# A graph kernel with a sorted edge list: how many of the list's scatters stand at each of three places

## The chip, the core and the metric

The kernel runs on one core of one Trainium2 chip. The metric is the device time of one execution in microseconds (us). TensorE is called PE here, VectorE DVE, ScalarE ACT, GpSimd POOL and SyncE SP. TensorE's granted clock is told as a share of 2.4 GHz, so 0.50 is 1.2 GHz.

## The reference

The input is a graph of 6250 nodes with 128 features each and 106,250 edges (src, dst), sorted by dst. Four graph layers follow each other, each as `x = x + layer(relu(layernorm(x)))`:

```
edge_index = jnp.stack([src, dst])
x = x + _L0_gnn_ref(relu(layernorm(x)), ...)   # hyperbolic layer: segment_sum(xt[s], r)
x = x + _L1_gnn_ref(relu(layernorm(x)), ...)   # attention over edges, then 25 spiking steps
x = x + _L2_gnn_ref(relu(layernorm(x)), ...)   # 4 edge types: segment_sum by dst, and by src
x = x + _L3_gnn_ref(relu(layernorm(x)), ...)   # two GCN convolutions
```

Each `segment_sum` gathers one row per edge and adds it to a node. The second sum of L2 goes over the edges by src, so it needs the edges in another order than they come in. The kernel makes that order itself, as a list.

## The kernel before

A *walk* goes over 832 tiles of 128 edges each, four tiles to a chunk, 208 chunks. POOL issues an indirect DMA per tile (line 619) that brings 128 rows into GATHERED; DVE makes a one-hot matrix (line 1309 or 1315); PE multiplies the rows by it (line 730) into PSUM; DVE adds the result to the right block of 128 nodes (line 1332). A chunk whose edges reach into a second block needs one more one-hot, product and addition: 48 times in 208 chunks, so a walk has 256 additions. DVE makes each addition only when PE has signalled its last matmul on a semaphore (`sums`).

The order of the program is:

- Walk l0 (layer L0). Beside it DVE works out for each edge its place in the list (PLACE) and the two numbers to be put there (REC).
- The end of L0 and the normalisation and dense product of L1 (DVE, ACT and PE by turns in seven groups, `norm_groups`; ACT line 949 takes the transposed group from PSUM after PE line 713). The result goes to gat_tab in DRAM.
- The scores' walk g1: POOL gathers rows of gat_tab, SP stores them in order to gat_rows.
- A short stretch that finds each node's highest score, and then walk gb, which reads gat_rows back by SP's DMAs (line 564), so POOL gathers nothing in it. DVE weighs the rows (line 1705), ACT makes the exponentials (line 1040).
- The spikes: 25 steps in each of seven groups, on DVE, ACT and PE, straight-line code. Beside them the normalisation and the typed products of L2 are made; ACT (line 1065) puts them into GATHERED and SP stores them to typed_tab.
- Walk l2 (rows of typed_tab), then the list is read back (SP line 574), then walk l2b goes along the list, then walks l3a and l3b with their normalisations ahead.

The list is written to DRAM by 832 *scatters* (line 632): POOL issues an indirect DMA that writes 128 records of 8 bytes each to list_dram. They are in POOL's queue at three places, in the order of the program, and nothing but POOL's order sets when they run. They go in batches of 16 on two semaphores by turns, `listed_0` and `listed_1`; a batch waits until the batch before the last has landed:

```
            pool.wait_ge(placed, 1)
            scatter(range(EARLY))
            pool.wait_ge(s_stored, 16 * (NG + 1))
            walk("g1", gat_tab, XW, SRCI)
            scatter(range(EARLY, MIDDLE))
            pool.wait_ge(walks["gb"].added, NCH + 2)
            scatter(range(MIDDLE, NT))
```

The wait on `s_stored` is for gat_tab, that on `added` is for the last addition of walk gb, and behind the last line POOL waits for the typed stores and starts walk l2. The first part is called early here, the second middle, the third late.

Of the kernel before, what the change touches and what calls it, by code (L numbers as in the profile page):

```python
# [62 lines left out]
def program(nc, x, src, dst, etype, weight, w0, b0, w1, att_src, att_dst, b1,  # L63
# [34 lines left out]
    BUCKETS = NIT  # L98
    assert NB <= BUCKETS - 2
    BATCH = 16  # L100
    EARLY = 6 * BATCH
    MIDDLE = EARLY + 21 * BATCH
    assert NT % (2 * BATCH) == 0
    NBP = NB + 1
    NP3 = 3
# [15 lines left out]
    with ctx:  # L121
# [471 lines left out]
        def _(pool):  # L593
# [18 lines left out]
            def walk(name, table, width, rows, rows_at=G3):  # L612

                wk = walks[name]
                for c in range(NCH):
                    u = c % RING
                    pool.wait_ge(wk.free, c + 1)
                    for t in range(CT):
                        pool.indirect_dma_start(out=rows_at[:, u * CT + t, 0:width], out_offset=None, in_=table,  # L619
                                                in_offset=bass.IndirectOffsetOnAxis(  # L620
                                                    ap=rows[:, c * CT + t:c * CT + t + 1], axis=0),
                                                ).then_inc(wk.gathered[u], 16)
# [3 lines left out]
            def scatter(tiles):  # L626

                for t in tiles:
                    turn, k = divmod(t // BATCH, 2)
                    if t % BATCH == 0 and turn:  # L630
                        pool.wait_ge(listed[k], turn * (16 * BATCH))
                    pool.indirect_dma_start(out=list_dram,  # L632
                                            out_offset=bass.IndirectOffsetOnAxis(ap=PLACE[:, t:t + 1], axis=0),
                                            in_=REC[:, 2 * t:2 * t + 2], in_offset=None).then_inc(listed[k], 16)
# [9 lines that stand above are left out]
# [1210 lines left out]
```

## Time and profile before

| | us |
|---|---|
| median of 3 runs | 9876.37 (9863.92 to 9920.45) |
| the profiled execution, its own time | 9882.75 |
| span of the profile, first to last instruction | 9881.0 |
| early scatters, first to last | 1492.8 to 1633.5 |
| walk g1, first to last gather of POOL | 1661.4 to 2929.8 |
| middle scatters, first to last | 2931.0 to 3378.9 |
| walk gb, first to last addition | 3051.3 to 4012.3 |
| late scatters, first to last | 4012.9 to 4621.4 |
| walk l2, first gather of POOL | 4622.6 |

The stages follow each other, so a stage's length counts in full, and the busy share of an engine over the whole span says little about any one of them. Times in a timeline are from the span's start.

### The profile page before, as it was taken

To read this page: it belongs to the slowest core of one execution; us is meant where nothing else is said; L and a number is where in the kernel's file an instruction comes from. 1 tells how busy PE (TensorE), PEld (TensorE's weight loads), DVE (VectorE), ACT (ScalarE), POOL (GpSimd) and SP (SyncE) were. 2 spreads that over 40 slices of the span, in tenths; PEclk is the share of its full clock that TensorE was granted. 3 is DMA by queue.
4 is the path that set the end of the run, shared out by engine and by line. 5 is a ranking of instruction groups with operands and counts; after the bars stand their busy time and mean duration, and the time that the engine had idled before them with its cause. 6 is when DMAs were issued, how large, how long until landed. Compare 5 with 4: busy or idle time off the path is not lost. (4 is left out here: it accounts for less than half of the span.)

```text
span 9881.0 us, 80823 instructions
## 1 busy us (share of the span) xinstructions
PE 3242.5 (33%) x13790; PEld 2496.4 (25%) x13791; DVE 3400.4 (34%) x7346; ACT 1148.4 (12%) x1948; POOL 5817.3 (59%) x5837
## 2 busy tenths in 40 slices
PE   1344441000001266442444433233333333333332
PEld 1333331000001155211333320000233333333332
DVE  5334554000002155893222223333322222422224
ACT  1000002222220011572000000000100000100000
POOL 0666776666667500677666666666556665455563
PEclk6555555555555566565656555555555555555555
DMA  1211111444430133011222222222211111111111
GB/s 33 55 44 44 45 44 48 109 109 109 111 97 15 26 86 84 26 31 35 60 62 61 63 60 68 68 67 67 61 41 43 43 43 41 43 41 41 40 42 40
DMA packets 348608, 555.47 MB, mean 56 GB/s; under 512 B 121171, under 2 KB 200871, under 8 KB 348511
## 3 DMA queue, kind: packets, MB, share of 16 engines
q0 software_dynamic: 199680, 357.35, 14.9%
q1 hardware_dynamic: 148831, 197.20, 6.6%
q14 instruction: 82, 0.67, 0.0%
q8 instruction: 15, 0.25, 0.0%
HBM read 448.57 MB, written 105.56 MB: 56 GB/s over the span
## 5 line engine op out<-in xcount | busy, mean ns | idle before, releaser
L730 PE MATMUL PS<-GATHERED,OH 128*128 128x128 f32 (+2 forms) x9216 | 2280.7, 426 | 4022.9 <-DVE OH L1315 1220.5
L619 POOL DMA_INDIRECT GATHERED<-row_tab,SRCI x2496 | 2455.1, 984 | 1773.7 <-issue 743.0
L730 PEld LDWEIGHTS PS<-GATHERED,OH 128*128 128x128 f32 (+1 forms) x9216 | 1824.0, 291 | 4531.6 <-issue 2305.2
L632 POOL DMA_INDIRECT list_dram<-REC,PLACE x832 | 939.0, 1129 | 894.6 <-DVE ACC L1332 632.8
L619 POOL DMA_INDIRECT GATHERED<-gat_tab,SRCI x832 | 785.9, 945 | 510.3 <-issue 244.3
L619 POOL DMA_INDIRECT GATHERED<-typed_tab,KEYF x832 | 816.8, 982 | 398.1 <-issue 253.6
L619 POOL DMA_INDIRECT GATHERED<-typed_b_tab,PLACE x832 | 813.6, 978 | 402.9 <-issue 242.1
L1315 DVE TENSOR_SCALAR OH<-IOTA,DSTF,WF 128x128 f32 x2048 | 598.9, 359 | 624.5 <-issue 599.5
L730 PE MATMUL PS<-T,OH 128*128 128x132 f32 x2048 | 438.1, 389 | 542.7 <-issue 285.7
L1332 DVE TENSOR_TENSOR T<-T,PS 128x128 f32 x512 | 146.3, 286 | 1282.0 <-remote 813.1
L730 PEld LDWEIGHTS PS<-T,OH 128*128 128x128 f32 x2048 | 394.5, 288 | 586.4 <-issue 509.3
L1332 DVE TENSOR_TENSOR ACC<-ACC,PS 128x129 f32 (+1 forms) x512 | 147.9, 289 | 1037.4 <-remote 533.5
L1309 DVE TENSOR_TENSOR OH<-IOTA,DSTF 128x512 f32 (+1 forms) x512 | 353.3, 690 | 131.5 <-issue 117.6
L787 PE MATMUL PS<-AMP,EQ 128*128 x832 | 60.4, 177 | 1027.9 <-ACT EQ L1006 743.2
L1332 DVE TENSOR_TENSOR X<-X,PS 128x128 f32 x256 | 73.4, 287 | 869.5 <-remote 479.6
L1309 DVE TENSOR_TENSOR OH<-IOTA,REC 128x512 bf16 (+1 forms) x256 | 177.7, 694 | 517.9 <-issue 516.7
L1622 DVE TENSOR_REDUCE EX<-PS 128x48 f32 x208 | 43.2, 208 | 908.4 <-issue 528.5
L928 ACT ACTIVATE H<-T,DINV 128x128 f32<-128x128 f32 x98 | 29.9, 394 | 2625.3 <-DVEq L1825 2625.3
L787 PEld LDWEIGHTS PS<-AMP,EQ 128*128 128x128 bf16 x832 | 38.3, 107 | 1049.1 <-issue 1049.1
L1002 ACT ACTIVATE SCR<-ROWI,SM 128x512 bf16<-128x512 int16 x208 | 150.0, 721 | 760.9 <-issue 715.1
L866 PE MATMUL PS<-ACC,WSB 128*128 128x448 bf16 x350 | 144.9, 514 | 283.2 <-ACT ACC L1045 283.2
L1309 DVE TENSOR_TENSOR OH<-IOTA,SM 128x512 f32 (+1 forms) x256 | 177.6, 694 | 123.7 <-issue 121.0
(268 smaller groups left out, 3394.8 us busy)
## 6 DMA issues: line engine op xcount, KB each, us to landing
gat_rows<-GATHERED SPq DMA_DIRECT2D x208, 264.0 KB
GATHERED<-gat_rows SPq DMA_DIRECT2D x208, 264.0 KB
GATHERED<-row_tab,SRCI POOLq DMA_INDIRECT x2496
ROWI<-dst_rows SPq DMA_DIRECT2D x208, 128.0 KB
typed_b_tab<-ACC SPq DMA_DIRECT2D x49, 384.0 KB
list_dram<-REC,PLACE POOLq DMA_INDIRECT x832
GATHERED<-gat_tab,SRCI POOLq DMA_INDIRECT x832
GATHERED<-typed_tab,KEYF POOLq DMA_INDIRECT x832
```

The costliest lines, as they stand in the source:

```text
L619: pool.indirect_dma_start(out=rows_at[:, u * CT + t, 0:width], out_offset=None, in_=table, in_offset=bass.IndirectOffsetOnAxis(ap=rows[:, ...
L632: pool.indirect_dma_start(out=list_dram, out_offset=bass.IndirectOffsetOnAxis(ap=PLACE[:, t:t + 1], axis=0), in_=REC[:, 2 * t:2 * t + 2], ...
L730: last = mm(bank(p)[:, 0:r.shape[1]], onehot(p, t, 1, onehots_), r, start=(t == 0), stop=(t == CT - 1))
L787: last = mm(bank(k)[:, t * AW:(t + 1) * AW], onehots_[:, t * P:(t + 1) * P], AMP[:, bass.ds(b * AW, AW)], start=True, stop=True)
L866: last = mm(SPIKES[:, k, :], IDB, SPK[t % 2][:, k * (GB * D // 2):(k + 1) * (GB * D // 2)], start=(t == 0), stop=(t == LIF_T - 1))
L928: last = nc.scalar.activation(H3[:, b, :], T3[:, b, :], ACT.Copy, scale=DINV[:, b:b + 1])
L1002: nc.scalar.activation(SCRB[:, CE:2 * CE], ROWI[:, u * CE:(u + 1) * CE], ACT.Abs, bias=NODE[:, bass.ds(first, 1)], scale=float(FAR)).then_ ...
L1309: return v.tensor_tensor(onehot(p, 0, CT, of).rearrange("p (t w) -> p t w", t=CT), IOTA[:, bass.ds(b * P, P)].rearrange("p (o w) -> p o w" ...
L1315: last = v.tensor_scalar(onehot(p, t), IOTA[:, bass.ds(b * P, P)], DSTF[:, bass.ds(c * CT + t, 1)], weights[:, bass.ds(c * CT + t, 1)], AL ...
L1332: return v.tensor_tensor(dest, dest, bank(p)[:, 0:F], ALU.add)
L1622: return v.tensor_reduce(o, bank(k)[:, 0:n * NP3].rearrange("p (t i k) -> p t k i", t=CT, i=NP3), axis=AX.X, op=ALU.add)
```

## The change

Two constants are changed: the scatters are split 64, 480 and 288 in place of 96, 336 and 400. Their number, their order and the batches of 16 stay.

```
--- before.py
+++ after.py
@@ -98,8 +98,8 @@
     BUCKETS = NIT
     assert NB <= BUCKETS - 2
     BATCH = 16
-    EARLY = 6 * BATCH
-    MIDDLE = EARLY + 21 * BATCH
+    EARLY = 4 * BATCH
+    MIDDLE = EARLY + 30 * BATCH
     assert NT % (2 * BATCH) == 0
     NBP = NB + 1
     NP3 = 3
```

PE, DVE, ACT and SP run the same instructions in the same order as before; only POOL's queue differs. At the first place, between walk l0 and walk g1, POOL's queue was, with what each row waits for in brackets:

```order
L632 DMA list_dram<-REC,PLACE 106496x2 [waits placed]
L632 DMA list_dram<-REC,PLACE 106496x2 x31
L632 DMA list_dram<-REC,PLACE 106496x2 [waits listed_0]
L632 DMA list_dram<-REC,PLACE 106496x2 x15
L632 DMA list_dram<-REC,PLACE 106496x2 [waits listed_1]
L632 DMA list_dram<-REC,PLACE 106496x2 x15
L632 DMA list_dram<-REC,PLACE 106496x2 [waits listed_0]
L632 DMA list_dram<-REC,PLACE 106496x2 x15
L632 DMA list_dram<-REC,PLACE 106496x2 [waits listed_1]
L632 DMA list_dram<-REC,PLACE 106496x2 x15
L619 DMA GATHERED<-gat_tab,SRCI 128x132 [waits free_g1,s_stored]
```

and with the change it is:

```order
L632 DMA list_dram<-REC,PLACE 106496x2 [waits placed]
L632 DMA list_dram<-REC,PLACE 106496x2 x31
L632 DMA list_dram<-REC,PLACE 106496x2 [waits listed_0]
L632 DMA list_dram<-REC,PLACE 106496x2 x15
L632 DMA list_dram<-REC,PLACE 106496x2 [waits listed_1]
L632 DMA list_dram<-REC,PLACE 106496x2 x15
L619 DMA GATHERED<-gat_tab,SRCI 128x132 [waits free_g1,s_stored]
```

Two batches have gone from ahead of the gathers of g1. At the second place POOL waits for the end of walk gb (`added_gb`); in the kernel before, 21 batches stood ahead of this wait and 25 behind it:

```order
L632 DMA list_dram<-REC,PLACE 106496x2 [waits listed_0]
L632 DMA list_dram<-REC,PLACE 106496x2 x15
L632 DMA list_dram<-REC,PLACE 106496x2 [waits listed_1,added_gb]
L632 DMA list_dram<-REC,PLACE 106496x2 x15
L632 DMA list_dram<-REC,PLACE 106496x2 [waits listed_0]
```

With the change 30 batches stand ahead of it and 18 behind it, and the wait falls on the other semaphore's turn:

```order
L632 DMA list_dram<-REC,PLACE 106496x2 [waits listed_1]
L632 DMA list_dram<-REC,PLACE 106496x2 x15
L632 DMA list_dram<-REC,PLACE 106496x2 [waits listed_0,added_gb]
L632 DMA list_dram<-REC,PLACE 106496x2 x15
L632 DMA list_dram<-REC,PLACE 106496x2 [waits listed_1]
```

So nine batches moved from behind the end of walk gb to beside it: two that had been early and seven that had been late, the numbers being counted in the list's order.

## Rows read from the trace of the kernel before

**Rows 1.** The page's head: the span, and each engine's busy time (share) and instructions.
```profile
span 9881.0 us, 80823 instructions
PE 3242.5 (33%) x13790; PEld 2496.4 (25%) x13791; DVE 3400.4 (34%) x7346; ACT 1148.4 (12%) x1948; POOL 5817.3 (59%) x5837
```

**Rows 2.** POOL's scatters by stretch: count, min/median/max ns, first and last start.
```profile
L632 POOL DMA_INDIRECT list_dram<-REC,PLACE x64: 965/969/7180, 1492.8 to 1591.2; - x64
...
L632 POOL DMA_INDIRECT list_dram<-REC,PLACE x336: 965/969/4138, 2931.0 to 3378.9; - x168
...
L632 POOL DMA_INDIRECT list_dram<-REC,PLACE x241: 965/969/1442, 3046.0 to 3357.6; - x121
...
L632 POOL DMA_INDIRECT list_dram<-REC,PLACE x288: 965/1301/7244, 4012.9 to 4468.9; - x144
```

**Rows 3.** POOL in order of time: start, us, instruction, [idle ahead <-what ended it].
```profile
1633.52 0.97 POOL L632 DMA_INDIRECT list_dram<-REC,PLACE  x1 [0.30 <-issue]
1661.41 0.99 POOL L619 DMA_INDIRECT GATHERED<-gat_tab,SRCI  x1 [26.92 <-DMA gat_tab<-ACC]
...
3378.86 1.21 POOL L632 DMA_INDIRECT list_dram<-REC,PLACE  x1 [0.90 <-issue]
4012.91 0.97 POOL L632 DMA_INDIRECT list_dram<-REC,PLACE  x1 [632.84 <-DVE ACC L1332]
...
4622.62 0.99 POOL L619 DMA_INDIRECT GATHERED<-typed_tab,KEYF  x1 [0.30 <-issue]
```

**Rows 4.** DVE's additions of walk gb in two stretches (columns as in Rows 2).
```profile
L1332 DVE TENSOR_TENSOR ACC<-ACC,PS x16: 291/292/293, 3062.4 to 3396.3; 128x132 f32 x16
...
L1332 DVE TENSOR_TENSOR ACC<-ACC,PS x240: 283/291/294, 3396.3 to 4012.3; 128x132 f32 x120
```

**Rows 5.** Two stretches of walk gb: engines' busy us (count), granted clock, DMA.
```profile
3300.00:3350.00 50.00, 2.10 (x8) 1.82 (x8) 3.37 (x6) 0.43 (x2) 38.11 (x40) 0.50 0.06 12
...
3450.00:3500.00 50.00, 33.44 (x152) 30.20 (x152) 27.03 (x52) 7.08 (x18) 0.00 (x0) 0.64 0.28 78
```

**Rows 6.** Walk gb in order of time, with scatters beside it and behind them.
```profile
3062.38 0.29 DVE L1332 TENSOR_TENSOR ACC<-ACC,PS 128x132 f32 x1 [8.73 <-issue]
...
3064.47 2.10 PE L730 MATMUL PS<-T,OH 128*128 128x132 f32 x8 [8.58 <-DVE OH L1309]
3084.08 0.29 DVE L1332 TENSOR_TENSOR ACC<-ACC,PS 128x132 f32 x1 [19.75 <-remote]
...
3405.48 0.29 DVE L1332 TENSOR_TENSOR ACC<-ACC,PS 128x132 f32 x1 [7.21 <-remote]
```

**Rows 7.** The dense groups of L1, with early scatters beside them, in order of time.
```profile
1594.89 0.92 ACT L949 ACTIVATE ROWI<-PS 128x896 f32<-128x896 f32 x1 [3.08 <-PE PS L713]
...
1619.44 1.70 PE L713 MATMUL PS<-IDENT,H 128*128 128x128 f32 x7
1638.27 0.92 ACT L949 ACTIVATE ROWI<-PS 128x896 f32<-128x896 f32 x1 [20.25 <-remote]
...
1653.21 0.92 ACT L949 ACTIVATE ROWI<-PS 128x896 f32<-128x896 f32 x1 [1.70 <-PE PS L713]
```

**Rows 8.** The same dense groups ahead of walk l3a, no scatters beside them.
```profile
7074.21 0.92 ACT L949 ACTIVATE ROWI<-PS 128x896 f32<-128x896 f32 x1 [3.08 <-PE PS L713]
...
7103.64 0.92 ACT L949 ACTIVATE ROWI<-PS 128x896 f32<-128x896 f32 x1 [0.88 <-PE PS L713]
7104.45 3.94 ACT L969 ACTIVATE T<-PS,DINV 128x128 f32<-128x128 f32 x14
7111.61 0.94 POOL L619 DMA_INDIRECT GATHERED<-row_tab,SRCI  x1 [57.91 <-DMA row_tab<-T]
```

**Rows 9.** ACT's last three typed blocks, at the end of the spikes, in order of time.
```profile
4523.31 0.60 ACT L1065 ACTIVATE GATHERED<-PS 128x512 f32<-128x512 f32 x1 [0.36 <-issue]
4526.44 0.60 ACT L1065 ACTIVATE GATHERED<-PS 128x512 f32<-128x512 f32 x1 [2.53 <-PE PS L856]
4528.57 0.60 ACT L1065 ACTIVATE GATHERED<-PS 128x512 f32<-128x512 f32 x1 [1.53 <-remote]
```

More of the change, by code:

```diff
@@ L100, in program @@
     BATCH = 16
-    EARLY = 6 * BATCH
-    MIDDLE = EARLY + 21 * BATCH
+    EARLY = 4 * BATCH
+    MIDDLE = EARLY + 30 * BATCH
     assert NT % (2 * BATCH) == 0
```

## The prediction

> **What bounds the kernel now.** The page's head comes first [rows 1]: no engine is busy for more than 59% of the 9881.0 us, so the length is made of stages that follow each other, each with a limit of its own, and the change can only act in the stages beside which scatters stand. Next come the scatters by stretch [rows 2] and POOL in order of time [rows 3]. The reader is to see in them where POOL itself holds a stage up. Ahead of walk g1 it does not: the last early scatter starts at 1633.52, and then POOL sits idle for 26.92 us until gat_tab has landed. Beside walk gb it does not either: behind the last middle scatter at 3378.86 it waits 632.84 us for the walk's last addition. At the end of the spikes it does: the first gather of walk l2 starts at 4622.62, 0.30 us behind the last of the late scatters, which is the work it was queued behind.
>
> Then I read how the work beside the scatters goes. Walk gb makes 16 additions from 3062.4 to 3396.3, that is one per 333.9 / 15 = 22.26 us, while POOL issues scatters, and 240 from 3396.3 to 4012.3, one per 616.0 / 239 = 2.58 us, when it has stopped [rows 4]. The stretches say that nothing is busy in the slow part but POOL: PE 2.10 us of 50, DVE 3.37, DMA share 0.06, against 33.44, 27.03 and 0.28 later [rows 5]. The timeline says what it waits for. PE ends its matmuls at 3064.47 + 2.10 = 3066.57, and DVE makes the addition that waits only for their signal at 3084.08, 17.5 us later [rows 6]. So a signal from PE takes 17.5 us to be seen while scatters are in full flow. One addition still comes late behind the last scatter (7.21 us idle ahead of 3405.48), and then the pace is free.
>
> The same stands in the early part: PE ends at 1619.44 + 1.70 = 1621.14, ACT goes on at 1638.27, 17.1 us later and 4.75 us behind the start of the last early scatter [rows 7]. At 1594.89, by contrast, ACT had no such delay. There the long DVE operations just before it had held POOL back: 64 scatters took from 1492.8 to 1591.2, that is 1.56 us each [rows 2]. Beside the spikes POOL is held back in the same way (456.0 us for 287 steps, 1.59 us each), and beside the walk it is not (311.6 us for 240 steps, 1.30 us each) [rows 2]. I take the delay to build up only where POOL issues at its full 1.3 us.
>
> **The change, part by part.** Three places, three terms.
>
> *Early, 96 to 64.* The last early scatter starts now at 1591.2 instead of 1633.5. Its issuing time buys nothing, since POOL waits for gat_tab anyway. What is bought is the delay of PE's signals. From the first to the last transposed group ACT takes 1653.21 - 1594.89 = 58.32 us [rows 7]; the same seven groups ahead of walk l3a, with no scatter beside them, take 7103.64 - 7074.21 = 29.43 us [rows 8]. The ends of both agree: 8.20 us from the last group to the first gather in the one [rows 3, 7], 7.97 us in the other [rows 8]. So this term is 29.43 - 58.32 = -28.9 us, and g1 starts near 1632.5. Bounds: -31 from spread between the two dense shapes, -17 if only the one long wait goes. DVE, ACT and SP do the same work as before and have the cover they have in rows 8.
>
> *Middle, 336 to 480.* Start and pace are those of now: the first of them follows the last gather of g1, and the final chunks of the scores, the highest scores and the first chunks of gb meet the same scatters as before. 144 more scatters at 1.298 us are 187 us more of the slow pace. In them the walk makes 187 / 22.26 = 8.4 additions that it no longer has to make at 2.58 us: 21.7 us back. Net +165.3 us on the end of gb, and so on the start of the spikes. Bounds: at the shortest step seen, 0.97 + 0.30 = 1.27 us [rows 3], the 144 take 183 us and give 183 - 21 = +162; at the whole middle part's pace, 447.9 us for 335 steps, 1.337 us each [rows 2], they give 192.5 - 22.3 = +170.
>
> *Late, 400 to 288.* The 288th late scatter starts at 4468.9, 456 us behind the first [rows 2]. The last typed block leaves ACT at 4528.57 + 0.60 = 4529.17 [rows 9], so with 288 scatters POOL is done 60 us before the data that walk l2 gathers exists. What comes last then is the typed store. A store of this kind took from ACT's end at 7104.45 + 3.94 = 7108.39 to the first gather at 7111.61, 3.2 us [rows 8]; so l2 can start at 4532.4 in old time, 90.2 us sooner than 4622.62. The last two blocks also waited 2.53 and 1.53 us for PE where the one before had 0.36 [rows 9]; with no scatter beside them up to 3.4 us more goes. I take -92; bounds -88 (the list's read-back by SP now runs beside the last store) and -95. The spikes themselves do not get shorter: their steps are DVE's work, and no delay shows beside POOL's slower issue.
>
> Nothing is added to the waits: each batch keeps its wait, and the wait for gb's end has only scatters behind it, on which nobody waits before the typed stores are through. Walks l2, l2b, l3a and l3b are not touched.
>
> Sum: -28.9 + 165.3 - 92 = +44 us. On the profiled execution's 9882.75 that is 9927; this execution was 6.4 us above the median of 9876.37, so against the median I say 9920. About 0.5%, 49 us, is what a measurement of this kernel can tell from no change (its three runs lie 57 us apart), and +44 us, or 0.45%, stands just inside.
>
> One rule of the Trainium skill speaks against the middle term: its page "SBUF — State Buffer", section "Who interferes with whom", says that a DMA never contends with a compute engine. By that rule, the nine batches beside walk gb would cost nothing; that is the first rival below. The trace does not agree so far: no engine's work is lengthened, but a signal between two engines comes 17.5 us late.
>
> **The rivals.**
>
> *Faster: the slow pace belongs to the walk's beginning, not to the scatters.* Then the first 17 additions of gb are slow whatever POOL does, the 144 scatters cost nothing, the early groups gain nothing, and only the late term is left: 9876 - 92 = 9784. It decides if the pace goes up at about 3396 minus the shift, with scatters still running. For it: in the trace the slow pace meets the walk's start. Against it: the pace changes within 27 us of the last scatter, and ACT's long wait ends 4.75 us behind the last early one [rows 3, 6, 7]. Chance 0.04.
>
> *Slower: the early gain does not come.* The 64 scatters that remain leave a backlog which delays PE's signals in the groups behind 1594.89 anyway. The sum is then +73 us, 9949. For it: one addition was still late 26.6 us behind the last middle scatter [rows 3, 6]. Against it: at 1594.89, 3.7 us behind the start of the 64th scatter, ACT saw PE's signal at once. Chance 0.08.
>
> *Slower: walk l2 starts later than the typed store allows*, because the list's read-back or another wait takes POOL's place. With half of the late term the sum is +90 us, 9966. For it: SP's next step, the read-back, moves to just behind the last store. Against it: it reads the same bytes beside the first gathers of l2 today without a pause. Chance 0.04.
>
> *The change does nothing that can be seen* cannot be, with 187 us of scatters moved beside a walk that crawls under them, unless its terms cancel, and that is nearly the forecast.
>
> **How the numbers follow.** My forecast has the chance 0.84, and its own range is 9890 to 9950: the terms' bounds add up to +36 (-31 + 162 - 95) and +65 (-17 + 170 - 88), that is 9912 to 9941, and the median of a few runs may lie some 10 to 20 us off on either side. In it the time falls above 9925.8, the 0.5% line, with about 0.30 and below with 0.54. With both slower rivals, slower by over 0.5% has 0.42; within 0.5% has 0.54; faster 0.04. The range 9885 to 9955 takes in the forecast's own and the first slower rival; what it leaves out is the rest of the rivals and some noise.
>
> **What would show each step.** In the profile after: 64 scatters ahead of 1592, ACT's seven groups of L1 29 to 31 us apart from first to last, g1's first gather near 1632; some 25 additions of gb at 22 us in place of 16, and the free pace only behind the last middle scatter, 187 us later in the stage; the first gather of l2 idle until the typed store lands, some 60 us behind the last late scatter. I am wrong if the additions speed up while scatters still run, if ACT still waits some 17 us in the dense groups of L1, or if POOL's idle time ahead of l2 ends on something else than the typed store.

## The result and the profile after

The changed kernel takes 9942.56 us (median of 14 runs, 9906.45 to 9974.61), the kernel before 9887.71 us beside it (14 runs, 9863.92 to 9920.45). The ratio is 1.005, 95% interval 1.0036 to 1.0065: a little slower. The prediction was 9920 us, worked out as 44 us above a median that stood at 9876.37. The profiled executions are 36.0 us apart (spans 9917.0 and 9881.0 us), the medians 54.9 us; the profiled execution of the change took 9918.71 us, 24 below its median, that of the kernel before 9882.75, 5 below.

The profile's head after, which answers to [rows 1]: the busy times are what they were.

```profile
span 9917.0 us, 80823 instructions
...
PE 3218.2 (32%) x13790; PEld 2472.1 (25%) x13791; DVE 3403.1 (34%) x7346; ACT 1148.7 (12%) x1948; POOL 5818.8 (59%) x5837
```

POOL's scatters after, by stretch, as in [rows 2]: the early 64, the middle 480, the part of the middle ones beside the slow additions up to 3329.2, those behind it, and the late 288.

```profile
L632 POOL DMA_INDIRECT list_dram<-REC,PLACE x64: 965/969/7078, 1490.8 to 1589.1; - x64
...
L632 POOL DMA_INDIRECT list_dram<-REC,PLACE x480: 963/969/4152, 2889.8 to 3537.7; - x160
...
L632 POOL DMA_INDIRECT list_dram<-REC,PLACE x244: 963/969/1427, 3013.4 to 3329.2; - x122
...
L632 POOL DMA_INDIRECT list_dram<-REC,PLACE x151: 965/969/1921, 3329.2 to 3537.7; - x151
...
L632 POOL DMA_INDIRECT list_dram<-REC,PLACE x288: 963/1300/6420, 4145.0 to 4599.5; - x144
```

POOL in order of time after, as in [rows 3]: the last early scatter, the first gather of g1, the last middle and first late scatter, the last late one, the first gather of l2.

```profile
1589.12 1.33 POOL L632 DMA_INDIRECT list_dram<-REC,PLACE  x1 [0.30 <-issue]
1629.49 0.99 POOL L619 DMA_INDIRECT GATHERED<-gat_tab,SRCI  x1 [39.04 <-DMA gat_tab<-ACC]
...
3537.69 0.97 POOL L632 DMA_INDIRECT list_dram<-REC,PLACE  x1 [0.30 <-issue]
...
4144.95 0.96 POOL L632 DMA_INDIRECT list_dram<-REC,PLACE  x1 [606.29 <-DVE ACC L1332]
...
4599.53 1.30 POOL L632 DMA_INDIRECT list_dram<-REC,PLACE  x1 [0.30 <-issue]
4660.43 1.20 POOL L619 DMA_INDIRECT GATHERED<-typed_tab,KEYF  x1 [59.60 <-DMA typed_tab<-GATHERED]
```

The reader is to see POOL's two waits for stores: it is idle for 39.04 us ahead of g1 (26.92 before) and for 59.60 us ahead of l2 (0.30 before, [rows 3]), where the idle time now ends on the typed store.

DVE's additions of walk gb after, in two stretches, as in [rows 4].

```profile
L1332 DVE TENSOR_TENSOR ACC<-ACC,PS x24: 291/292/293, 3046.7 to 3561.9; 128x132 f32 x24
...
L1332 DVE TENSOR_TENSOR ACC<-ACC,PS x230: 282/291/294, 3561.9 to 4144.4; 128x132 f32 x115
```

The slow step is (3561.9 - 3046.7) / 23 = 22.40 us, the free one (4144.4 - 3561.9) / 229 = 2.54 us, and the change from one to the other has moved with the last scatter, to 24 us behind it. The engines' busy time in three stretches of the walk (columns as in [rows 5]) shows the second stretch, free before, slow now:

```profile
3300.00:3350.00 50.00, 5.65 (x24) 5.21 (x24) 3.35 (x6) 1.71 (x3) 37.25 (x38) 0.53 0.06 12
3450.00:3500.00 50.00, 4.20 (x16) 3.64 (x16) 5.03 (x9) 0.65 (x3) 37.07 (x35) 0.50 0.08 17
3600.00:3650.00 50.00, 33.00 (x168) 29.39 (x168) 30.30 (x59) 8.60 (x21) 0.00 (x0) 0.73 0.34 92
```

ACT's first and last transposed group of L1 after, which answer to [rows 7], and its last two typed blocks, which answer to [rows 9]:

```profile
1591.51 0.92 ACT L949 ACTIVATE ROWI<-PS 128x896 f32<-128x896 f32 x1 [3.07 <-PE PS L713]
...
1621.56 0.92 ACT L949 ACTIVATE ROWI<-PS 128x896 f32<-128x896 f32 x1 [1.70 <-PE PS L713]
...
4656.35 0.60 ACT L1065 ACTIVATE GATHERED<-PS 128x512 f32<-128x512 f32 x1 [0.26 <-PE PS L856]
4657.31 0.60 ACT L1065 ACTIVATE GATHERED<-PS 128x512 f32<-128x512 f32 x1 [0.36 <-PE PS L856]
```

The seven groups take 1621.56 - 1591.51 = 30.05 us from first to last, where they took 58.32, and no wait of 20 us is left in them. The waits of 2.53 and 1.53 us of the last two typed blocks are gone as well.

So the 36.0 us between the two profiled executions are made up as follows. Each part runs from one start to the next, so they add up.

| part | before | after | difference | predicted |
|---|---|---|---|---|
| start to the first early scatter | 1492.8 | 1490.8 | -2.0 | 0 |
| from there to g1's first gather | 168.6 | 138.7 | -29.9 | -28.9 |
| g1's gathers, to the first middle scatter | 1269.6 | 1260.3 | -9.3 | 0 |
| from there to gb's last addition | 1081.3 | 1254.6 | +173.3 | +165.3 |
| from there to l2's first gather | 610.3 | 516.0 | -94.3 | -92 |
| from there to the end | 5258.4 | 5256.6 | -1.8 | 0 |

### The profile page after: what moved, and what is told of

The parts are those of the page before. It is cut to its first block and busy times, and to the rows that moved or that the text cites. A ratio compares the mean times of both kernels' runs of the same rounds, so it can differ in the third digit from the quotient of the medians.

```text
span 9917.0 us, 80823 instructions
## 1 busy us (share of the span) xinstructions
PE 3218.2 (32%) x13790; PEld 2472.1 (25%) x13791; DVE 3403.1 (34%) x7346; ACT 1148.7 (12%) x1948; POOL 5818.8 (59%) x5837
## 5 line engine op out<-in xcount | busy, mean ns | idle before, releaser
L928 ACT ACTIVATE H<-T,DINV 128x128 f32<-128x128 f32 x98 | 29.9, 394 | 2616.7 <-DVEq L1825 2616.7
```

## The experiments

Two questions had to be told apart. Is the slow pace of walk gb that of the scatters, or of the walk's beginning? And if it is the scatters: does PE's signal wait for scatters that have not landed yet, or is it POOL's issuing that holds it up, and at what pace? All edits are made in the kernel before, unless said otherwise. A run with one time was profiled once; the kernel before took 9874.74 to 9890.6 us (medians) beside the experiments.

**No scatter beside the walk.** The split is 96, 0 and 736.

```
-    MIDDLE = EARLY + 21 * BATCH
+    MIDDLE = EARLY + 0 * BATCH
```

> The split is 96, 0 and 736: no scatter stands beside walk gb. My theory (scatters in full flow make PE's signals late): all 256 additions of gb go at the free pace of about 2.6 us from the first on, so the walk takes some 660 us in place of 961; the 336 scatters that are now late cost 1.27 us each at the end of the spikes, 428 us; with some 40 us less in the end of the scores that is about +85 us on the kernel before, near 9970. Rival (the slow pace belongs to the walk's beginning): the first 17 additions are 22 us apart as before, and the time is near 10310.

It took 9991.34 us, beside 9890.6 of before. The additions of walk gb and the late scatters in it, by line:

```profile
L1332 DVE TENSOR_TENSOR ACC<-ACC,PS x256: 281/291/294, 3000.0 to 3650.5; 128x132 f32 x128
...
L632 POOL DMA_INDIRECT list_dram<-REC,PLACE x736: 963/970/6422, 3651.0 to 4691.4; - x184
```

All 256 additions go at 650.5 / 255 = 2.55 us from the very first. The slow pace is not that of the walk's beginning; it comes with the scatters. What the walk gains, 736 late scatters give back: they last to 4691.4, and the first gather of l2 follows at 4692.69.

**The early part kept.** The split is 96, 448 and 288, the change with its early term undone.

```
-    MIDDLE = EARLY + 21 * BATCH
+    MIDDLE = EARLY + 28 * BATCH
```

> The split is 96, 448 and 288: the early part as before, the late part as in the change. My theory: the seven dense groups of L1 take 58 us again from first to last (29 in the change), some 24 additions of gb are 22 us apart, walk l2 waits for the typed store; 7 batches at about +19 and -94 at the end give +35 to +42 us on the kernel before, near 9927. Rival (the early scatters have no part in the dense groups' length): the groups stay near 30 us.

It took 9936.43 us. Two of ACT's transposed groups of L1 in it wait as long as before or longer:

```profile
1602.22 0.92 ACT L949 ACTIVATE ROWI<-PS 128x896 f32<-128x896 f32 x1 [9.88 <-issue]
1633.77 0.92 ACT L949 ACTIVATE ROWI<-PS 128x896 f32<-128x896 f32 x1 [28.67 <-remote]
```

From its first early scatter (1488.1) to g1's first gather (1654.55) it takes 166.4 us, where the change took 138.7 and before 168.6. So the early gain belongs to the two batches taken from ahead of g1 and to nothing else. The other two terms stand here as well: from the first middle scatter (2921.3) to the last addition (4134.55) 1213.2 us, 131.9 more than before for 112 scatters, and from there to l2's first gather (4650.87) 516.3 us.

**Smaller batches.** The split of before, with batches of 8, and of 4. A batch waits for the one before the last, so at most 16, or 8, scatters can be under way in place of 32.

```
-    BATCH = 16
-    EARLY = 6 * BATCH
-    MIDDLE = EARLY + 21 * BATCH
+    BATCH = 8
+    EARLY = 12 * BATCH
+    MIDDLE = EARLY + 42 * BATCH
...
+    BATCH = 4
+    EARLY = 24 * BATCH
+    MIDDLE = EARLY + 84 * BATCH
```

> The split is that before (96, 336, 400), the batches are of 8 scatters in place of 16, so at most 16 are issued and not landed in place of 32. Theory 1 (PE's signal stands behind the scatters that are issued and not yet landed): the delay falls from 17.5 to about 9 us, additions beside scatters come each 13 to 15 us, POOL's pace stays near 1.3 us; about 8 more additions are made beside the scatters and the early groups gain some 10 us: -30 us on the kernel before, a ratio near 0.997. Theory 2 (the delay comes from POOL's issuing itself, not from what has not landed): delay and time stay, ratio 1.000.

> The split is that before (96, 336, 400), the batches are of 4 scatters, so at most 8 are issued and not landed. Theory 1 (the signal stands behind scatters not yet landed): the delay falls to about 4 or 5 us, additions beside scatters come each 9 us, some 20 more are made beside them, the early groups gain some 25 us: -80 us on the kernel before, a ratio near 0.992, if POOL's pace stays near 1.3 us. If landing takes longer than four issues, POOL's pace gets slower by its waits and the late part pays for it. Theory 2 (POOL's issuing itself): delay 17.5 us, ratio 1.000 or above.

Neither did anything: ratio 0.9998 (0.9978 to 1.0017) with batches of 8 and 0.9992 (0.9975 to 1.001) with 4.

To read the delay, matmuls and additions have to be paired by the order of the program. DVE makes the one-hots of the next chunk (line 1354) before it waits for a chunk's sums (line 1355) and adds them (line 1360). So the addition that follows a chunk's one-hots belongs to the chunk before. In the kernel before, in order of time, beside [rows 6]:

```profile
3049.03 3.86 PE L730 MATMUL PS<-T,OH 128*128 128x132 f32 x16 [17.68 <-DVE OH L1309]
3053.80 2.10 PE L730 MATMUL PS<-T,OH 128*128 128x132 f32 x8 [0.91 <-issue]
...
3063.63 0.69 DVE L1309 TENSOR_TENSOR OH<-IOTA,DSTF 128x512 f32 x1
...
3105.78 0.29 DVE L1332 TENSOR_TENSOR ACC<-ACC,PS 128x132 f32 x1 [19.79 <-remote]
```

The matmuls at 3064.47 use the one-hots of 3063.63. The addition at 3084.08 is that of the chunk ahead, whose matmuls ended at 3053.80 + 2.10 = 3055.90; their own comes at 3105.78, 3105.78 - 3066.57 = 39.2 us behind their end. Two chunks are under way at once, so an addition still comes every 22 us. `remote` says that the semaphore rose just before the addition, with no recorded instruction ending near enough to have raised it. The ends of matmuls are modelled in a profile; that PE had begun the next chunk's matmuls at 3064.47, 19.6 us ahead of the addition at 3084.08, speaks for a late signal and not for late matmuls.

PE's matmuls in order of time, with batches of 4:

```profile
3060.67 2.10 PE L730 MATMUL PS<-T,OH 128*128 128x132 f32 x8 [10.70 <-DVE OH L1309]
```

and two additions behind them, of which the second is theirs:

```profile
3080.27 0.29 DVE L1332 TENSOR_TENSOR ACC<-ACC,PS 128x132 f32 x1 [19.75 <-remote]
3101.97 0.29 DVE L1332 TENSOR_TENSOR ACC<-ACC,PS 128x132 f32 x1 [19.79 <-remote]
```

The signal is 3101.97 - 3062.77 = 39.2 us late, as before. POOL still issued a scatter every 1.27 us, so the eight that may be under way were never a limit. The theory that the signal stands behind a pile of scatters that have not landed falls; what is left is POOL's issuing itself.

**A pause behind each middle scatter.** POOL fills a tile that nobody reads behind each scatter beside the walk; a fill waits for the fill before, which has long ended. The split is that of before in the runs with 128x1, 128x128 and 128x512 elements, and that of the change in a further one with 128x128.

```
+                    if paced:
+                        if t > EARLY:
+                            pool.wait_ge(paused, t - EARLY)
+                        pool.memset(PAUSE[:, :], 0.0).then_inc(paused, 1)
...
-            scatter(range(EARLY, MIDDLE))
+            scatter(range(EARLY, MIDDLE), True)
```

> Split 96, 336, 400 as before; behind each of the 336 middle scatters POOL also fills a tile of 128x1 that nobody reads (0.10 us in the trace of before, and whatever its issue costs), each waiting for the fill before. The pace of the scatters should come from 1.34 us to some 1.4 to 1.5. Theory that PE's signals are late only where POOL issues at its full pace of 1.27 us: the additions of walk gb in the first 430 us go faster than one per 22 us, by how much tells how sharp the edge is; from no change (9888) down to 9600. Theory that any scatter in POOL's queue delays the signals, at whatever pace: one addition per 22 us as long as scatters last, and they last some 40 us longer: about 9920.

> As the run with the tile of 128x1, with a tile of 128x128 (0.21 us). Pace some 1.5 to 1.6 us, that of the scatters beside the spikes, which hurt nothing. Theory of the full pace: all 256 additions near 2.58 us each, 650 us from first to last, walk gb ends near 3650 to 3700 in place of 4012, time about 9590. Theory of any scatter: 336 scatters last some 75 us longer at one addition per 22 us, about 9950.

> As the run with the tile of 128x1, with a tile of 128x512 (an estimate of 0.5 us, from 0.10 us for 1 element and 0.21 us for 128). Pace some 1.9 to 2.0 us. Theory of the full pace: no better than with the smaller fill if that is already free of the delay; the 336 scatters last some 650 us, as long as the free walk, so the time stays about 9590. If the delay fades slowly with the pace, this one is the fastest of the three. Theory of any scatter: some 200 us more of the slow walk, about 10060.

> Split 64, 480, 288 as after the change, with the fill of 128x128 behind each of the 480 middle scatters. Theory of the full pace: the 480 take 480 x 1.55 = 744 us from 2890 to 3634, beside a free walk gb that ends near 3650 in place of 4144; early and late terms stay, so about 9943 - 490 = 9450, a ratio near 0.956 to before. Theory of any scatter: some 85 us more than after the change, about 10030, a ratio of 1.014.

Measured: 9839.15 us with 128x1, 9782.52 with 128x128, 9554.15 with 128x512 (before 9875.46). The change's split with 128x128 took 9792.22, a ratio of 0.992 (0.9891 to 0.9949). POOL in order of time, with the fill of 128x1:

```profile
3062.96 0.97 POOL L634 DMA_INDIRECT list_dram<-REC,PLACE  x1 [0.19 <-issue]
3063.93 0.12 POOL L640 MEMSET PAUSE<- 128x1 f32 x1
3064.23 0.97 POOL L634 DMA_INDIRECT list_dram<-REC,PLACE  x1 [0.19 <-issue]
```

the additions of walk gb with the fill of 128x512, by line:

```profile
L1338 DVE TENSOR_TENSOR ACC<-ACC,PS x256: 277/291/294, 3014.0 to 3659.4; 128x132 f32 x128
```

and the engines' busy time between 3060 and 3380 in the same run, with the columns of [rows 5]:

```profile
3060.00:3380.00 320.00, 206.39 (x1019) 185.04 (x1019) 187.95 (x358) 55.58 (x129) 288.17 (x359) 0.71 0.34 88
```

POOL is busier than ever there (288 of 320 us), a scatter is issued every 1.68 us, and yet the walk runs free: 645.4 us from first to last addition, where it took 961.0. So it is not the scatters' presence that holds PE's signals up, but how closely they follow each other. With the fill of 128x128 the free and the slow pace alternate, and two expectations missed for that reason, 9590 us for the split of before and 9450 for the change's: a step of 1.36 us is not slow enough.

**A pause without a fill.** Each middle scatter waits until the one ahead of it in its batch has landed.

```
+                    elif apart:
+                        pool.wait_ge(listed[k], (turn * BATCH + t % BATCH) * 16)
```

> Split 96, 336, 400 as before, without any fill: beside walk gb each scatter waits until the one ahead of it in its batch has landed. A landing is some 2 us behind the issue, so the pace falls to some 2.1 us by waiting alone, and 336 scatters last some 705 us, to about 3640. Theory that issuing back to back is what delays PE's signals: the additions run near 2.58 us each, walk gb ends near 3660 as with the large fill, time about 9560. Theory that the fill itself lets the signals through (with the smallest fill the pace stayed 1.27 us, and yet the additions came every 11 us in place of 22): one addition per 22 us for some 590 us, time about 10110.

It took 9827.23 us. POOL in order of time beside the walk and at the end of the late scatters:

```profile
3080.77 0.97 POOL L634 DMA_INDIRECT list_dram<-REC,PLACE  x1 [1.41 <-DMA list_dram<-REC,PLACE]
3083.15 0.97 POOL L634 DMA_INDIRECT list_dram<-REC,PLACE  x1 [1.41 <-DMA list_dram<-REC,PLACE]
...
4529.50 0.97 POOL L634 DMA_INDIRECT list_dram<-REC,PLACE  x1 [0.30 <-issue]
4530.78 0.99 POOL L619 DMA_INDIRECT GATHERED<-typed_tab,KEYF  x1 [0.30 <-issue]
```

The additions run free without any fill, 640.7 us from first to last, so it is the pause, or the slower step that it brings, that matters and not what POOL does in it. The time missed its 9560 because I sized the pause too small: a step is 2.38 us at the least and 2.79 on the mean, 260 of the 336 are out when the walk ends, and the rest hold l2 up until 4530.78.

**The combination.** Split 80, 432 and 320, with a fill behind each early and middle scatter, of 128x384 and of 128x256.

```
-    EARLY = 6 * BATCH
-    MIDDLE = EARLY + 21 * BATCH
+    EARLY = 5 * BATCH
+    MIDDLE = EARLY + 27 * BATCH
...
-            scatter(range(EARLY))
+            scatter(range(EARLY), True)
...
-            scatter(range(EARLY, MIDDLE))
+            scatter(range(EARLY, MIDDLE), True)
```

> The combination that the runs so far point to: split 80, 432, 320, with a fill of 128x384 behind each early and middle scatter, a pace of some 1.57 us. Theory of the full pace: the dense groups of L1 take 30 us in place of 58, the first gather of g1 near 1630; all additions of gb free, its end near 3640; the 432 middle scatters end ahead of that, near 3580; the late 320 take 490 to 510 us and end just as the typed blocks do, 516 us behind gb's end; walk l2 near 4155, time about 9440, a ratio of 0.955 to before. If the edge of the delay lies above 1.57 us, gb has slow stretches as with the fill of 128x128, and the time lies between 9500 and 9700.

> As the run with the fill of 128x384, with a fill of 128x256, a pace of some 1.47 us. Nothing waits for the scatters' end in that split, so if 1.47 us is slow enough the time is the same, about 9440, and if it is not, gb has slow stretches as with 1.36 us (there 876 us for the walk in place of 650) and the time is 9550 to 9680.

9423.53 us (ratio 0.9541, 0.951 to 0.9572) and 9458.44 us (0.9562, 0.9522 to 0.9603): both are some 4.5% faster than the kernel before, and cannot be told from each other. The additions with 128x384, by line:

```profile
L1338 DVE TENSOR_TENSOR ACC<-ACC,PS x256: 277/291/294, 3005.3 to 3654.8; 128x132 f32 x128
```

POOL in the same run, in order of time, ahead of g1, at the end of the walk and ahead of l2:

```profile
1645.97 0.43 POOL L640 MEMSET PAUSE<- 128x384 f32 x1
1646.56 1.00 POOL L621 DMA_INDIRECT GATHERED<-gat_tab,SRCI  x1 [0.16 <-issue]
...
3643.16 0.44 POOL L640 MEMSET PAUSE<- 128x384 f32 x1
3655.34 0.97 POOL L634 DMA_INDIRECT list_dram<-REC,PLACE  x1 [11.75 <-DVE ACC L1338]
...
4159.93 0.97 POOL L634 DMA_INDIRECT list_dram<-REC,PLACE  x1 [0.30 <-issue]
4171.14 1.22 POOL L621 DMA_INDIRECT GATHERED<-typed_tab,KEYF  x1 [10.24 <-DMA typed_tab<-GATHERED]
```

The middle scatters end 12 us ahead of the walk and the late ones 10 us ahead of the typed store, so both covers are used up nearly whole. One expectation missed: g1 starts at 1646.56 and not near 1630, straight behind the 80 paced early scatters, which end later than gat_tab lands. The dense groups themselves went free (ACT's seven from 1574.99 to 1603.91).

The runs with a pause, side by side. The step of the scatters is the median between two starts; the additions are those made before the last middle scatter, with their mean step; all from the traces.

| pause behind a scatter | step of scatters, us | additions beside them | mean step, us |
|---|---|---|---|
| none (the kernel before) | 1.27 | 16 | 21.5 |
| fill 128x1, 0.11 us | 1.27 | 38 | 10.7 |
| fill 128x128, 0.22 us | 1.36 | 68 | 6.1 |
| the same, 480 scatters | 1.36 | 95 | 6.3 |
| fill 128x256, 0.33 us | 1.47 | 219 | 2.6 |
| fill 128x384, 0.43 us | 1.58 | 250 | 2.6 |
| fill 128x512, 0.54 us | 1.68 | 204 | 2.5 |
| wait for the landing | 2.59 | 256 | 2.5 |

The median hides a part of the step: between 3060 and 3380 the kernel before issues 245 scatters, with the fill of 128x1 they are 227, with 128x256 204.

**The same behind the gathers.** On top of the combination with 128x256, a fill of 128x1 behind each gather of the walks. (The walks that gather are six, and their gathers 4992; the expectation miscounts them.)

```
                                                 ).then_inc(wk.gathered[u], 16)
+                        fill(1)
```

> The split 80, 432, 320 with a fill of 128x256 behind each early and middle scatter, as in the run at a ratio of 0.956, and now a fill of 128x1 behind each of the 4160 gathers of the five walks that gather rows as well. With scatters this smallest fill left the pace at 1.27 us and brought the additions from one per 22 us to one per 11. The walks take 1.45 to 1.66 us per gather where POOL alone would need 1.25. Theory that late signals of PE hold these walks back too: walks l2 (1226 us), l2b (1216), l3a (1374) get shorter, by anything up to 832 x 0.2 = 170 us each; the ratio falls below 0.95. Theory that the walks are held by the chain from the landed rows through DVE and PE, or by POOL itself: no change or some 10 us slower per walk, ratio 0.955 to 0.965.

Ratio 0.9587 (0.956 to 0.9615), against 0.9562 without: nothing gained. Walk l2 takes 1224.5 us from first to last gather (without the fill 1226.2), l2b 1214.5 (1215.6), l3a 1299.4 (1292.3). Yet late signals stand in these walks too. DVE's waits for PE's sums in walk l2 that end on `remote` (us in total, times, longest), in the kernel before, in the combination with 128x256, and with the fill behind the gathers:

```profile
DVE X L1332 <- remote: 479.6, 76, 17.0
...
DVE X L1338 <- remote: 507.5, 76, 16.4
...
DVE X L1345 <- remote: 497.2, 67, 14.8
```

Walk gb with no scatter beside it has no such wait. So this small a fill leaves the late signals in walk l2 as they are; whether a longer one would remove them, and what that would be worth, was not tried.

## Why the prediction was right, and where it was off

The three terms came about as they were told; one size was off, and one reading of the trace was wrong.

*Early, predicted -28.9, measured -29.9.* The seven groups take 30.05 us and g1 starts at 1629.49, forecast near 1632. The rival that the remaining 64 scatters would still delay the groups is dismissed by those rows, and the run that kept 96 early shows the waits back (28.67 us).

*Middle, predicted +165.3, measured +173.3.* This is the term that was mis-sized, and it ends 3 us outside its bounds. The step "144 more scatters at 1.298 us are 187 us" was wrong: they lasted 647.9 us where the 336 took 447.9, so 200.0 us more, 1.389 us each. The pace of 1.298 holds up to about 3329 in both kernels (now 244 scatters in 315.8 us, 1.300 each); the 151 behind it take 208.5 us, 1.390 each, with single ones of up to 1.92 us. The kernel before had only 38 scatters in that stretch, so its mean hid their pace. What comes back in the free part was undersized as well: from the last middle scatter to the last addition 606.7 us in place of 633.4, 26.7 us less, where 21.7 was forecast. 200.0 - 26.7 = +173.3. The long ones come for the most part once per addition (1.91 us at 3386.25 and at 3407.95, behind the additions at 3382.71 and 3405.12). Why they grew longer there is open.

*Late, predicted -92, measured -94.3.* POOL is idle for 59.60 us ahead of l2, and what ends it is the typed store, 60.9 us behind the last late scatter; forecast were 60. The rival that another wait takes POOL's place there is dismissed by that row.

*The reading of 17.5 us.* The addition at 3084.08 was paired with the matmuls that ended at 3066.57, and it belongs to those that ended at 3055.90; a signal is 39.2 us late in full flow. No term of the sum uses the 17.5 us: the middle one goes by the step between additions, 22.26 us, and the early one by ACT's groups, so the forecast does not change. The 17.1 us of the early part stand, as ACT and PE take the groups one by one there.

*What was not forecast.* Walk g1 took 1259.1 us from first to last gather in the profiled execution, and 1268.4 before. The change does not reach these gathers, and in the first four experiments they took 1260.3 to 1269.5 us, so this is put down to spread between executions, without a proof. The three terms add up to +49.1 us, 5 more than forecast; the other rows of the table, -13.1 us, bring the profiles to +36.0, and the medians are 54.9 apart. That the forecast of +44 lies between the two is partly luck. The median of before itself came out 11.3 us higher with more runs; 9887.71 + 44 would have been 9932, and the measured 9942.56 is 11 above that.

*The reasons behind the terms.* The faster rival, that the slow pace belongs to the walk's beginning (9784 us), falls with the run that has no scatter beside it. It was also what followed from the Trainium skill's page "SBUF — State Buffer", section "Who interferes with whom", by which a DMA never contends with a compute engine. As far as work goes the trace agrees, an addition takes 0.29 us beside scatters and without; but the nine batches were not free. The inference "I take the delay to build up only where POOL issues at its full 1.3 us" held in its direction beside walk gb: the delay fades as the median step grows from 1.27 to 1.47 us. Whether it goes by the pause behind each scatter or by the mean step was not told apart: a fill of 0.11 us leaves the median at 1.27 us and halves the time of an addition, but it also leaves 227 scatters in the stretch that held 245. The word "backlog", for what would delay the signals, fits in part. The delay does build up, over the second, third and fourth chunk of the walk (3049.03 + 3.86 = 3052.89, and 3062.38 - 3052.89 = 9.5, 3084.08 - 3055.90 = 28.2, then 39.2 us), and it outlasts the scatters, as one addition was still late 26.6 us behind the last. But it is not made of scatters that have not landed: with at most eight under way the delay is still 39.2 us, and a scatter lands some 2.4 us behind its issue (3080.77 to 3083.15 in the run that waits for it). By which path POOL's close issuing holds up a signal from PE was not shown.

PE's signals are not all that is late beside unbroken scatters. At the end of L0, with the early scatters running, small operations of DVE follow each other in 0.25 us, and from 1525.94, 33 us behind the first scatter, to 1543.44 for the most part in 1.40 us, each waiting for DVE's own operation before:

```profile
1524.93 0.21 DVE L1120 TENSOR_TENSOR SM<-SM 128x49 f32<-128x49 f32 x1
1525.18 0.19 DVE L1124 TENSOR_SCALAR SM<-SM 128x49 f32<-128x49 f32 x1
...
1530.84 0.19 DVE L1124 TENSOR_SCALAR SM<-SM 128x49 f32<-128x49 f32 x1 [1.19 <-DVE SM L1120]
1532.24 0.21 DVE L1120 TENSOR_TENSOR SM<-SM 128x49 f32<-128x49 f32 x1 [1.21 <-DVE SM L1124]
```

The change leaves this stretch as it is, and that the scatters are its cause is not shown. If the 8 matmuls and 8 weight loads of an addition (from 3064.47 and 3064.44 on) took such a turn each, the step would be 16 x 1.40 = 22.4 us, near the 22.26 measured; this is an estimate from these rows, and no run tests it.

## What to carry to other kernels

Where one engine issues indirect DMAs back to back beside a chain that hands over between engines, read the gap between the end of the producer's work and the start of the consumer's: busy shares show nothing of it. Pair the two by the order of the program and not by nearness in time, which here gave 17.5 us for 39.2. A few tenths of a microsecond of pause behind each issue can be worth more than any way of dividing the same transfers; here the division moved 0.5%, the pause with the old division 3.3% (9554.15 beside 9875.46 us), and the pause with a division fitted to it 4.5%. When a count is raised, price the added ones by the pace of the last ones in the trace, not by the mean over the part.

## What was not expected of the hardware

With POOL issuing a scatter every 1.27 us, DVE took up a signal of PE 39.2 us behind the end of the matmuls; with 0.33 to 0.54 us of filling behind each the walk showed no delay, though POOL was busy for 288.17 of 320 us. Walk gb took 961.0 us from first to last addition with 336 scatters beside it, 649.5 us with 432 paced ones, and 650.5 us with none.
